# Up products of the expert tiles from split factors, and a deeper pipeline in the gated cell

### Which function is being tuned?

```python
# cell, per head
D_mat = jnp.exp(log_D - max_log_D)
C = qk * D_mat
normalizer = jnp.maximum(jnp.abs(C.sum(axis=-1, keepdims=True)), jnp.exp(-max_log_D))
h = jnp.einsum('hst,htd->hsd', C / (normalizer + EPS), vh)      # then a layer norm
# feed-forward
def _ffn(x, w1, w2, w3):
    return jax.nn.silu(x @ w1.T) * (x @ w3.T) @ w2.T            # gate, up, down
out = sum over shared blocks of _ffn(xf, ...) + sum over the 2 chosen experts of weight * _ffn(xf, ...)
```

### Which lines change?

The up columns of all experts are split as well: ScalarE's casts and VectorE's subtractions come in more and larger pieces, at two places in a unit, and one subtraction goes to GpSimd. The halves of the last 512 up columns lie over X, so ScalarE waits for stores of X before it writes them. The tiles' up product has three passes for each half of the features, and VectorE no longer keeps a float32 copy of the turned tile. In the cell ScalarE's copies, TensorE's turning back and VectorE's finish of a pair come one pair later, and GpSimd writes its first exponents before it splits. Buffers of several stages change places; blanks of the attention's value tiles are written inside the tile loop, the second tile's load waits for the last shared product, and a wait of ScalarE for the sums goes.

```diff
     BY_DVE = 3
     PIECES = 8
-    EARLY = 5
+    SPLIT = {3: 1, 4: 1, 6: 1, 7: 5}
...
             split(rw_raw, flat(rw[:, 0]), flat(rw[:, 1]))
-            pool.wait_ge(raw_loaded, 16)
-            for n in range(EARLY):
-                piece(n)
             for i in range(BY_DVE, PAIRS):
                 exponents(i)
-                if EARLY + i - BY_DVE < PIECES:
-                    piece(EARLY + i - BY_DVE)
+                if i == BY_DVE:
+                    pool.wait_ge(raw_loaded, 16)
+                done = sum(SPLIT.get(past, 0) for past in range(i))
+                for n in range(done, done + SPLIT.get(i, 0)):
+                    piece(n)
...
                 values(i)
-                turn_back(i)
+                if i >= 1:
+                    turn_back(i - 1)
+            turn_back(PAIRS - 1)
...
-                if i >= 1:
-                    keep_out(i - 1)
-            keep_out(PAIRS - 1)
+                if i >= 2:
+                    keep_out(i - 2)
+            for i in (PAIRS - 2, PAIRS - 1):
+                keep_out(i)
...
                 weights(i)
-                if i >= 1:
-                    finish(i - 1)
-            finish(PAIRS - 1)
+                if i >= 2:
+                    finish(i - 2)
+            for i in (PAIRS - 2, PAIRS - 1):
+                finish(i)
...
-        SPLIT = {16: 3, 17: 4, 18: 5, 25: 6, 26: 7, 28: 2, 29: 0, 30: 1}
+        main, last = (0, GATE_UP), (GATE_UP, 4 * HID)
+        HI_MID = {29: [(3, 512, 1024)], 30: [(0, 1024, GATE_UP)], 31: [(2, *last)]}
+        HI_END = {16: [(4, *main)], 17: [(5, *main)], 18: [(4, *last)], 19: [(5, *last)], 20: [(3, *last)], 25: [(6, *main)],
+                  26: [(7, *main)], 27: [(6, *last), (7, *last)], 28: [(2, *main), (3, 0, 512)],
+                  29: [(3, 1024, GATE_UP), (0, 0, 1024)], 30: [(1, *main)], 31: [(0, *last), (1, *last)]}
+        LO = {16: [(4, *main)], 17: [(5, *main)], 18: [(4, *last)], 19: [(5, *last)], 20: [(3, *last)], 25: [(6, *main)],
+              26: [(7, *main)], 27: [(6, *last), (7, *last)], 28: [(2, *main)], 29: [(3, *main)], 30: [(0, *main)],
+              31: [(2, *last), (0, *last), (1, *last)]}
...
+                else:
+                    act.wait_ge(x_stored[e // 2 - 1], 16)
+                    if e == 2:
+                        act.wait_ge(hlo_ready, NU - 1)
+                act.copy(hi_cols(e, first, end), W[:, e, first:end]).then_inc(whi_ready, 1)
...
                 silu(u)
+                for piece in HI_MID.get(u, []):
+                    split_hi(*piece)
                 keep_hhi(u)
-                if u in SPLIT:
-                    split_hi(u)
+                for piece in HI_END.get(u, []):
+                    split_hi(*piece)
...
+                if i == 1:
+                    sp.wait_ge(h_used, NSH0 * HT * NCH)
                 sp.dma_start(x[p][:], xg_dram[ds(i * 128, 128), :]).then_inc(x_loaded[p], 16)
...
                 for k in range(KT):
-                    at = (KT + k) * HID
-                    last = pe.matmul(up[p][:], xT[p][:, k], W[:, ds(e, 1), at:at + HID], start=(k == 0), stop=(k == KT - 1))
+                    cols = slice((KT + k) * HID, (KT + k + 1) * HID)
+                    whi = W_hi[0][:, ds(e, 1), KT * HID:GATE_UP] if k == 0 else W_hi[1][:, ds(e, 1), :]
+                    pe.matmul(up[p][:], xT_hi[p][:, k], whi, start=(k == 0), stop=False)
+                    pe.matmul(up[p][:], xT_hi[p][:, k], W[:, ds(e, 1), cols].bitcast(F32R), start=False, stop=False)
+                    last = pe.matmul(up[p][:], xT_lo[p][:, k], whi, start=False, stop=(k == KT - 1))
                 last.then_inc(up_ready, 1)
...
-                dve.tensor_copy(xT[p][:].rearrange("p k t -> p (k t)"), x_turned[:, 0:D])
```

More of the change, by code:

```diff
@@ L40 @@
 LATE_COLS = WN - HID
-BELOW_MIDDLE = 8456
+GATE_UP = 3 * HID
+BELOW_ROWS, BELOW_HALVES = 12336, 2208
 LAST_FIRST_BLOCK = NSH0 * HT * NCH - HT
@@ L336, in _ @@
             sp.dma_start(sum_dram[T:T + 128, :], blank_rows[0:128, 0:D]).then_inc(sums_blank, 16)
+            sp.wait_ge(split_done, 1)
+            sp.dma_start(raw, w1_dram).then_inc(raw1_loaded, 16)
         @block.gpsimd
@@ L523, in attention_tiles @@
         with ExitStack() as place:
[L524 to L527, removed]
+            for p in range(2):
+                sb(f"v1{p}", [128, CH, NH1, 32], F32, place)
+        sb("cb0", [128, HT, 512])
+        sb("cb1", [128, HT, 512])
+        sb("prT2", [128, 4, 128])
         for n, shape in (("bq4", [128, KT]), ("bkm", [128, 2, KT]), ("bvt", [128, D]), ("nmx0", [128, 4, 4]), ("nmx1", [128, 4, 4]),
@@ L1533, in top1, with shared_feed_forward @@
     dve.drain()
-def shared_feed_forward(nc, block, sems, X, XN, plain, W, W_hi, x_halves, w_dram, under_tokens, raw1, raw1_loaded, shared, rw, eb, h, hstd, cst, home, slots_blank,
+def shared_feed_forward(nc, block, sems, X, XN, plain, middle, W, W_hi, x_halves, w_dram, under_tokens, raw1, raw1_loaded, shared, rw, eb, h, hstd, cst, home, slots_blank,
                         xg_dram, sums, x_stored, slots, slot_weight, tile_expert, tanh_col):
@@ L1551, in shared_feed_forward @@
         two = lambda f, n, *a: [f(f"{n}{p}", *a) for p in range(2)]
-        hhi, hlo = two(sb, "hhi", [128, 512], F32R), two(sb, "hlo", [128, 512], F32R)
+        hhi, hlo = ([middle[n], sb(f"{name}1", [128, 512], F32R)] for n, name in enumerate(("hhi", "hlo")))
         hid1 = sb("hid1", [128, 512])[:]
         hid_of = lambda u: hid1 if u % 2 else plain[u >= NU - U]
-        SPLIT = {16: 3, 17: 4, 18: 5, 25: 6, 26: 7, 28: 2, 29: 0, 30: 1}
-        nth_split = {e: n + 1 for n, e in enumerate(SPLIT.values())}
+        main, last = (0, GATE_UP), (GATE_UP, 4 * HID)
[6 more added lines that the diff above has]
+              31: [(2, *last), (0, *last), (1, *last)]}
+        in_order = [piece for u in range(NU) for table in (HI_MID, HI_END) for piece in table.get(u, [])]
+        nth_hi = {(e, end): n + 1 for n, (e, first, end) in enumerate(in_order)}
+        hi_cols = lambda e, first, end: W_hi[0][:, e, first:end] if end <= GATE_UP else W_hi[1][:, e, first - GATE_UP:end - GATE_UP]
         hrstd = sb("hrstd", [128, B])
@@ L1660, in _ @@
                 pool.wait_ge(scattered2[part], 16 * B // 2)
+            pool.wait_ge(whi_ready, nth_hi[(1, GATE_UP)])
+            main_cols = W[:, 1, 0:GATE_UP]
+            pool.tensor_tensor(main_cols.bitcast(F32R), main_cols, hi_cols(1, *main).bitcast(F32), ALU.subtract
+                               ).then_inc(added, 1)
         @block.tensor
@@ L1792, in block1_hi, with split_hi @@
                 act.copy(shared[1][0][:, cols], raw1[:, cols]).then_inc(block_hi, 1)
-            def split_hi(u):
-                e = SPLIT[u]
+            def split_hi(e, first, end):
                 act.wait_ge(w_loaded[e], 16)
-                if e < 3:
+                if end <= GATE_UP and e < 4:
                     act.wait_ge(h_used, LAST_FIRST_BLOCK)
-                elif e == 3:
+                elif end <= GATE_UP:
                     act.wait_ge(logits_ready, 1)
-                act.copy(W_hi[:, e], W[:, e, 0:KT * HID]).then_inc(whi_ready, 1)
+                elif e < 2:
+                    act.wait_ge(h_used, NU - 1)
+                else:
[3 more added lines that the diff above has]
+                act.copy(hi_cols(e, first, end), W[:, e, first:end]).then_inc(whi_ready, 1)
             unscale(LATE[0])
@@ L1987, in add_half, with split_lo @@
                 last.then_inc(y_free, 1)
[L1989 to L1993, removed]
+            def split_lo(e, first, end):
+                dve.wait_ge(whi_ready, nth_hi[(e, end)])
+                cols = W[:, e, first:end]
+                dve.tensor_tensor(cols.bitcast(F32R), cols, hi_cols(e, first, end).bitcast(F32), ALU.subtract
+                                  ).then_inc(wlo_ready, 1)
             dve.reciprocal(hrstd[:], hstd[:])
@@ L2049, in _ @@
                     experts_of_tiles()
-                elif u in SPLIT:
-                    split_lo(u)
+                for piece in LO.get(u, []):
+                    split_lo(*piece)
         def add_last(dve):
@@ L2059, in add_last, with routed_tiles @@
             last.then_inc(y_free, 2)
-        return add_last, late_loaded, wlo_ready, choice_done, h_used, y_free
-def routed_tiles(nc, block, sems, X, W, W_hi, xg_dram, sum_dram, sums, sums_blank, x_stored, tile_expert, cst, y_stored, later, before):
-    add_last, late_loaded, wlo_ready, choice_done, h_used, y_free = before
+        return add_last, late_loaded, (wlo_ready, added), choice_done, h_used, y_free
+def routed_tiles(nc, block, sems, X, W, W_hi, xg_dram, sum_dram, sums, sums_blank, x_stored, tile_expert, cst, y_stored, v1, ones_ready,
+                 later, before):
+    add_last, late_loaded, (wlo_ready, wlo_pool_ready), choice_done, h_used, y_free = before
     with ExitStack() as ctx:
@@ L2077, in routed_tiles @@
         two = lambda f, n, *a: [f(f"{n}{p}", *a) for p in range(2)]
```

(31 more changed lines are left out.)

24 lines of the change are left out of this document (10 added, 14 removed).

### Where does the old version spend its time?

The page is one execution under the profiler, slowest core; times in us unless marked ns, Lnnn a source line. Parts: engine busy times, 40 slices in busy tenths (PEclk is TensorE's granted clock), DMA queues, the critical chain, the costliest instruction groups (busy, mean ns, idle before and its releaser), DMA issues.

```text
span 877.0 us, 14799 instructions
## 1 busy us (share of the span) xinstructions
PE 777.4 (89%) x5188; PEld 604.4 (69%) x5188; DVE 507.2 (58%) x1186; ACT 392.5 (45%) x806; POOL 227.8 (26%) x208
## 2 busy tenths in 40 slices
PE   4466389998999999999999888996788999999997
PEld 3355277787886777777777545655567878888886
DVE  5477865465354333333333488879766665765644
ACT  4468555243243222222222478778655434243222
POOL 0179110026602222222222328575310000000000
PEclk9878789999999999999999999999899999999999
DMA  8357651015251333333322510201004005050040
GB/s 302 125 183 294 227 213 63 1 38 186 90 181 46 61 60 61 79 73 61 61 49 36 158 76 13 73 14 74 1 1 98 1 3 121 0 109 14 16 107 25
DMA packets 37510, 74.44 MB, mean 85 GB/s; under 512 B 4448, under 2 KB 25568, under 8 KB 35680
## 3 DMA queue, kind: packets, MB, share of 16 engines
q1 hardware_dynamic: 30288, 64.16, 22.8%
q0 software_dynamic: 7152, 9.34, 6.7%
HBM read 59.76 MB, written 19.01 MB: 90 GB/s over the span
## 4 chain that ended last, share of the span: by engine, by line
PE 55%; DVE 15%; ACT 8%; DVEq 4%; issue 4%; DMA 2%; SPq 0%; ACTq 0%; POOLq 0%
PE t_y_ps L2177 7%; PE t_up L2159 7%; PE f_y L1732 4%; PE a_turned L972 2%; PE a_proj L849 2%; ACT a_hhi L1138 2%; PE a_score L950 2%; PE a_score L952 2%; PE a_score L951 2%; PE t_gate L2151 2%; PE t_gate L2152 2%; PE t_gate L2150 2%; PE t_h_turned L2166 2%; DVE a_hlo L1428 2%; PE a_turned L876 2%
## 5 line engine op out<-in xcount | busy, mean ns | idle before, releaser
L2128 POOL DMA_INDIRECT sums<-t_y,t_dest x39 | 60.8, 1559 | 156.3 <-DVEq L2250 149.2
L2209 ACT CAST t_xT_hi<-t_x_turned 128x256 fp32r<-128x256 f32 x39 | 14.5, 372 | 150.6 <-PE t_x_turned L2141 150.6
L2177 PEld LDWEIGHTS t_y_ps<-W,t_hidT 128*128 128x128 f32 x312 | 59.4, 191 | 25.1 <-issue 19.2
L2177 PE MATMUL t_y_ps<-W,t_hidT 128*128 x312 | 73.8, 380 | 0.8 <-ACT t_hidT L2219 0.8
L2159 PE MATMUL t_up<-W,t_xT 128*128 x156 | 73.4, 593 | 0.0
L1138 ACT CAST a_hhi<-a_hid 128x512 fp32r<-128x512 f32 x48 | 29.8, 620 | 85.0 <-DVEq L1426 84.2
L1428 DVE TENSOR_TENSOR a_hlo<-a_hid,a_hhi 128x512 fp32r<-128x512 f32 x48 | 33.2, 692 | 35.1 <-ACT a_hhi L1138 35.1
L1127 ACT ACTIVATE a_act_g<-a_score 128x512 f32<-128x512 f32 x48 | 28.6, 596 | 48.2 <-PE a_score L952 47.9
L2238 DVE TENSOR_TENSOR t_hid<-t_act_g,t_up 128x512 f32<-128x512 f32 x39 | 26.8, 688 | 39.5 <-ACT t_act_g L2214 35.1
L805 POOL TENSOR_TENSOR a_sc<-a_sc,a_nmx 128x512 f32<-128x512 f32 x32 | 33.3, 1042 | 54.7 <-DVE a_nmx L1274 54.7
L1087 ACT ACTIVATE a_pr<-a_sc,a_nmx 128x128 f32<-128x128 f32 x128 | 40.8, 391 | 14.0 <-DVE a_nmx L1274 14.0
(11 more groups left out here) (395 smaller groups left out, 2162.4 us busy)
## 6 DMA issues: line engine op xcount, KB each, us to landing
W<-in_w_dram SPq DMA_DIRECT2D x9, 1536.0 KB, 8.3
a_cb<-comb_rows SPq DMA_DIRECT2D x16, 512.0 KB, 7.9
W<-m_rows SPq DMA_DIRECT2D x14, 512.0 KB, 4.6
slot_tokens<-in_blank_rows_dram SPq DMA_DIRECT2D x1, 5031.0 KB, 21.7
t_x<-slot_tokens SPq DMA_DIRECT2D x39, 129.0 KB, 2.5
a_raw<-in_w_dram SPq DMA_DIRECT2D x3, 1536.0 KB, 6.3
X<-in_x_dram SPq DMA_DIRECT2D x4, 512.0 KB, 6.0
ctxT_all<-in_ctxT_dram SPq DMA_DIRECT2D x4, 512.0 KB, 8.5
```

The costliest lines, as they stand in the source:

```text
L2128: pool.indirect_dma_start(sum_dram, bass.IndirectOffsetOnAxis(ap=dest[p][:, 0:1].bitcast(U32), axis=0), y[p][:], None, compute_op=ALU.add) ...
L2177: last = pe.matmul(y_ps[p][:, 0:D], hidT[p][:, h], W[:, ds(e, 1), at:at + D], start=(h == 0), stop=(h == HT - 1))
```

### How long did it take before?

| | |
|---|---|
| median of 3 runs | 874.73 us (873.8 to 875.25) |
| profiled execution: its time, its span | 878.76 us, 877.0 us |
| busy share of the span: TensorE, VectorE, ScalarE, GpSimd | 89%, 58%, 45%, 26% |
| cell, ScalarE's first exponential to VectorE's last product | 39.1 to 103.4 us |
| shared feed-forward, to its last product | 104 to 269.7 us |
| tiles, first gate to last scatter-add landed | 271.3 to 493.7 us |
| TensorE busy and its granted clock, 300 to 400 us | 100%, 1.00 |
| split of 1024 columns: ScalarE's cast, VectorE's subtraction | 1.04 us, 1.23 us |
| stores of X into the sums, median to landing | 10.9 us |

### What did the forecast say?

TensorE was taken to set the tile stage's pace, VectorE to be busiest in the cell from the third pair on. Sum: 874.7 - 12.9 (tiles) - 3 (cell) + 1.5 (hand-over), about 860 us, range 853 to 867.

### What happened to the run time?

The edit saved 1.1% of the run time.

| | before | after |
|---|---|---|
| median | 874.33 us (873.8 to 875.25) | 864.2 us (863.99 to 865.52) |
| profiled execution: its time, its span | 878.76 us, 877.0 us | 864.05 us, 862.2 us |

The ratio is 0.9892, 95% interval 0.9879 to 0.9905: 10.1 us less. The spans differ by more, 14.8 us, because the execution profiled before was not an ordinary one: it took 4 us longer than the median. A second profile of the kernel before, taken among the experiments (875.35 us, span 873.5), is the better partner.

What follows compares the result with a forecast made beforehand.

Steps and rivals of the forecast that it cites:

- The up product in six passes: Tile stage: the up product priced like the gate, 1.39 us for 1.72, 0.33 us less per tile, 12.9 us over 39 tiles.
- The scatter-adds stay hidden: Tile stage: the next limit, scatter-adds 4.60 us apart back to back, stays hidden in a tile of about 5.16 us.
- VectorE's lost copy: Tile stage: VectorE loses a copy, but it waits for TensorE, so that is worth nothing.
- The cell gains 3 us net: Cell: VectorE, busiest from the third pair on, loses idle waits but pays at the end; net 3 us gained.
- The wait of 4.18 us: Cell: VectorE's idle time while GpSimd's exponents stood behind five pieces of splitting, claimed to go.
- the end cost its 2 us: Cell's end: three finishes in a row, each first needing TensorE's transposes, 0.97 us of idle, about two more than before.
- The splits mostly hide: Shared feed-forward: 8 x 1024 more columns to split mostly hide; about 1.5 us lost at the hand-over to the tiles.
- The other side: Shared units: ScalarE's waits for stores of X and the splits stall TensorE, about 880 us; chance of slower 0.04.

### Why was the prediction right, and where its sum was off?

The forecast was 860 us, within 853 to 867; the kernel took 864.2 us against 874.33. The direction and the mechanism were right. The gain was 10.1 us where the sum had 14.4. The tiles came out near their term and the shared part cost 1 us more than its own; the cell, which was to give 3 us, gave none.

- *The up product in six passes, three for each half of the features, saves 0.33 us per tile, 12.9 us.* Right. The main cause of the outcome is here: in TensorE's rows the up product fell from 1.72 to 1.40 us, VectorE's products of two tiles stand 5.185 us apart in place of 5.494, and the tile stage shrank by 12.3 us between profiles of ordinary executions. TensorE was busy for over 99% of 290 to 475 us in both. No run put the float32 product back alone; with the whole cell put back, the kernel still took 864.37 us (0.990 of the kernel before), so the gain does not come from the cell.
- *The scatter-adds stay hidden, with little room: 4.60 us apart at the least, in a tile of 5.16.* Right for this change, but the room was less. The 4.60 us came from the kernel before, where a scatter-add landed in 3.85 us (median), with a tile's load starting 1.6 us behind it. In the kernel after the load starts 1.0 to 1.4 us behind most of them, they land in 4.4 us (median), and most of GpSimd's waits are for the scatter-add before. When two thirds of the up product's passes were left out, 0.93 us of TensorE's work per tile, a tile still took 5.12 us. The change took nearly all that this product had to give.
- *VectorE's lost copy is worth nothing.* Nearly: put back, with a wait behind it, about 2 us of its 16 us showed, in one execution.
- *The cell gains 3 us net.* Wrong, and the step that failed. The cell took 64.4 us before and 64.3 to 65.8 us with the change, in five kernels. The wait of 4.18 us went, as forecast, and the end cost its 2 us. The count left out the start: with the finish one pair later VectorE has no work while ScalarE takes the exponentials of the third and the fourth of the 8 pairs, and it waited 2.52, 0.78, 1.03 and 2.53 us there, in all 6.86 us, as much as the 6.71 us of the kernel before in the same part; with the finish at the old place it waited 0.99 and 0.31 us. The count also took GpSimd's exponents to start as soon as the splitting was out of the way; they waited until 52.48 us for the transfer of the rows that they are made from. The two halves of the cell's change pull against each other. With GpSimd's order alone, at the old depth, the cell took 58.1 and 59.6 us in two runs and the kernel 857.75 and 858.31 us. With these rows loaded ahead of the shared block's weights, at the greater depth, the cell took 63.4 us and the wait of 2.53 us was gone.
- *The splits mostly hide, 1.5 us lost at the hand-over to the tiles, where the second tile's load waits.* The place was right, the size short and the reason another: the shared part grew by 2.6 us, and TensorE did not wait for the second tile's load. It waited 1.35 us for VectorE's last remainder, because of GpSimd's subtraction beside it: with that subtraction given to VectorE, the remainder took 0.69 us in place of 2.54, and the shared part 2.0 us less. The kernel was not faster for it (863.35 us), since the tiles took 1.3 us more.
- *The other side, ScalarE held by its waits for stores of X until TensorE stalls in several units.* Not so: ScalarE waited 1.62 us once, and TensorE's waits for ScalarE's halves between 140 and 272 us came to 3.0 us, against 2.4 us in the second profile of the kernel before.

That the time came so well inside the range is in part luck. About 2 us of the 10.1 were gained in the stage behind the tiles and can't be put down to the change: there the code is nearly the same, and its length varied from 387 to 394 us between kernels. The cell, the shared part and the tiles alone, as profiled, make 874.3 + 1.4 + 2.6 - 12.3 = 866 us.

### What carries over to other kernels?

A deeper pipeline is not slack for free: an engine that works in order gets its filler work later at the start and has it all in a row at the end, so count both ends, and try the depth and the reordering apart. Here the depth took back all that the reordering gave. When the bounding engine's work in a loop is cut, a transfer that was hidden can get slower as the timing moves, so a limit read from the kernel before can be too low; leave more of that work out, once, and see where the loop stops getting shorter. Here it stopped at 5.1 us, less than 0.1 us below the new tile. And before differences of stages are read from two profiles, see that each profile's own time agrees with the timed runs.

### What did the runs show of the hardware?

- A GpSimd subtraction held up VectorE, and VectorE held up GpSimd. A VectorE instruction with two SBUF inputs (512 columns, 0.69 us) took 2.54 us beside a GpSimd subtraction of 4.16 us and ended 0.54 us after it; it took 0.69 us again when the subtraction was gone. The Trainium skill, page GPSIMD Engine Reference, section 1 (Specifications), says that GpSimd's SBUF interfaces are shared with VectorE and contend with VectorE instructions that have two SBUF inputs. The traces agree, with the times above. The other way round, in the kernel before, a GpSimd instruction on 112 columns took 2.44 us beside a VectorE sum of 2.28 us that had started 0.08 us earlier; in the kernel after, with no such sum beside it, it took 0.37 us.
- The granted clock of the same code differs between executions: 0.91 against 1.00 in one stretch of attention, 394 against 387 us for the whole part behind the tiles. In one execution of the kernel before, TensorE idled 3.2 us in the shared part, and the clock behind it was at the lower level (0.5) for 6.8 us; in the next execution neither happened.
- A scatter-add of 128 rows into the sums landed in 3.85 us (median, kernel before) with a tile's load of 129 KB starting 1.6 us behind it, in 3.65 to 3.84 us (kernel after) with none beside it, and in 4.4 us (median of 25, kernel after) with the load starting 1.0 to 1.4 us behind it.
